# First stage of a three-stage decoder kernel rebuilt: moments by pairs of batches, rotation read from PSUM, tiles of 128 tokens, gate bias as a matmul

**Profiler page.** One profiled execution on the slowest core, in us unless ns is written; L12 is line 12 of the kernel. 1 busy time (PEld: TensorE's weight loads), 2 busy tenths in 40 slices (PEclk: granted clock), 3 DMA queues, 4 the chain that ended last, 5 costly groups with the idle time before them and its releaser, 6 DMA issues.

```text
span 795.3 us, 17775 instructions
## 1 busy us (share of the span) xinstructions
PE 692.3 (87%) x6438; PEld 424.0 (53%) x6438; DVE 564.0 (71%) x1061; ACT 485.9 (61%) x1222; POOL 462.7 (58%) x515
## 2 busy tenths in 40 slices
PE   0679976779899999999999999999989979889986
PEld 0345532445566566567567566567546555544543
DVE  4789992555785785696596597488476798767664
ACT  1334651434478487487487587578537789966633
POOL 2247844441377576586577578568535639876830
PEclk9989988779999999999999999999989999999999
DMA  8244626526443444444353353332241341000103
GB/s 256 101 138 139 205 71 158 124 66 107 108 61 84 116 66 98 109 68 95 94 90 92 89 90 89 80 78 72 53 150 43 88 116 55 28 28 15 42 25 113
DMA packets 81362, 73.53 MB, mean 92 GB/s; under 512 B 45757, under 2 KB 70478, under 8 KB 80124
## 3 DMA queue, kind: packets, MB, share of 16 engines
q1 hardware_dynamic: 81004, 71.93, 36.6%
q0 software_dynamic: 272, 0.47, 0.3%
HBM read 42.92 MB, written 9.24 MB: 66 GB/s over the span
## 4 chain that ended last, share of the span: by engine, by line
PE 58%; DVE 9%; POOL 7%; ACT 6%; issue 3%; DVEq 0%; ACTq 0%; POOLq 0%
PE b_ps L547 44%; PE b_ps L1532 3%; PE b_ps L1514 3%; PE b_ps L1544 2%; POOL b_pl L995 2%; ACT b_keys L1073 2%; DVE b_mx L1246 2%; DVE b_keys L1233 2%; PE b_ps L1546 1%; POOL b_keys L1035 1%; DVE b_self L1289 1%; DVE b_v L1422 1%; PE b_ps L1567 1%; POOL k_ch L1046 1%; POOL k_ch L1048 1%
## 5 line engine op out<-in xcount | busy, mean ns | idle before, releaser
L995 POOL TENSOR_TENSOR b_pl<-b_p,b_ph 128x300 f16<-128x300 f32 x256 | 193.0, 777 | 96.4 <-ACT b_ph L1100 96.4
L547 PE MATMUL b_ps<-k_xWkv,k_ch 128*128 128x512 f16 (+1 forms) x576 | 135.3, 386 | 8.9 <-DVE b_self L1223 7.9
L547 PE MATMUL b_ps<-k_ch,k_xWkv 128*128 128x361 f16 x768 | 132.8, 326 | 0.7 <-DVE b_self L1289 0.2
L1246 DVE TENSOR_REDUCE b_mx<-b_ps 100x1 f32<-100x722 f32 x128 | 114.9, 898 | 1.6 <-PE b_ps L1514 1.5
L1097 ACT ACTIVATE b_p<-b_ps 128x300 f32<-128x300 f32 x256 | 110.0, 430 | 9.5 <-PE b_ps L1532 8.8
L1100 ACT ACTIVATE b_ph<-b_ps 128x300 f16<-128x300 f32 x256 | 112.5, 439 | 0.0
L547 PEld LDWEIGHTS b_ps<-k_ch,k_xWkv 128*128 128x128 f16 x768 | 74.8, 100 | 45.0 <-issue 2.3
L547 PEld LDWEIGHTS b_ps<-k_xWkv,k_ch 128*128 128x128 f16 (+1 forms) x576 | 56.8, 103 | 69.3 <-DVE b_self L1223 8.4
L1239 DVE TENSOR_TENSOR b_v<-b_ps,b_v 128x512 f16<-128x512 f32 (+1 forms) x48 | 33.0, 690 | 79.8 <-ACT b_v L1082 79.8
L990 POOL TENSOR_TENSOR k_ch<-b_cst,k_ch 128x361 f16<-128x361 f32 x56 | 50.5, 904 | 66.4 <-ACT k_ch L1067 66.4
L1073 ACT ACTIVATE b_keys<-b_ps,cols 128x361 f16<-128x361 f32 x64 | 36.1, 564 | 80.5 <-PE b_ps L547 79.5
(11 more groups left out here) (272 smaller groups left out, 1472.8 us busy)
## 6 DMA issues: line engine op xcount, KB each, us to landing
b_kst<-b_keys SPq DMA_DIRECT2D x192, 90.2 KB, 2.2
b_cst<-in_ctx SPq DMA_DIRECT2D x56, 180.5 KB, 2.5
b_self<-q SPq DMA_DIRECT2D x24, 100.0 KB, 4.5
b_self<-k SPq DMA_DIRECT2D x24, 100.0 KB, 4.8
b_qst<-b_q SPq DMA_DIRECT2D x96, 25.0 KB, 1.9
b_self<-in_w_enc SPq DMA_DIRECT2D x4, 512.0 KB, 4.2
b_self<-in_w_dec SPq DMA_DIRECT2D x4, 512.0 KB, 3.8
v<-a_vbuf SPq DMA_DIRECT2D x8, 203.1 KB
```

The costliest lines, as they stand in the source:

```text
L547: mm = pe.matmul(out, stationary(a, c), moving(b, c), start=(start and i == 0), stop=(stop and i == len(steps) - 1))
L995: pool.tensor_tensor(pl[:, arg % 2, half, 0:T], p32[:, (2 * H * n + 2 * arg + t) % 3], ph[:, arg % 2, half, 0:T], ALU.subtract).then_inc(s ...
L1246: dve.tensor_reduce(mx[:, arg:arg + 1], ps[0:T, MX:MX + 2, 0:SH], AX.XY, ALU.max).then_inc(mx_done, 1)
```

**Timings so far.**

- median of 3 runs: 796.93 us (794.68 to 799.3)
- profiled execution, own time: 797.09 us
- its span: 795.3 us
- busy over the span: TensorE, VectorE, ScalarE, GpSimd: 692.3, 564.0, 485.9, 462.7 us
- mean granted clock of TensorE: 0.961
- busy in the first 200 us: TensorE, VectorE, ScalarE, GpSimd: 143.27, 135.13, 79.18, 87.11 us
- TensorE busy from 15 to 20, and from 20 to 25 us: 0.00, 2.08 us
- first work of the second stage: 130.14 us

**Task.**

```python
x = x + self_attention(layernorm(x), ...)       # x: (8, 100, 512) float32
x = x + cross_attention(layernorm(x), ctx, ...) # ctx: (8, 722, 512)
x = x + expert_ffn(layernorm(x), ...)
# self_attention, 16 heads of 32:
def proj(w, b):
    return (x @ w.T + b).reshape(Bx, Tx, H, HD).transpose(0, 2, 1, 3)
Q, K, V = (proj(wq, bq), proj(wk, bk), proj(wv, bv))
def rope(t):
    x1, x2 = (t[..., ::2], t[..., 1::2])
    t_rot = jnp.stack([-x2, x1], axis=-1).reshape(t.shape)
    return t * cos + t_rot * sin
Q, K = (rope(Q), rope(K))
pd = jax.nn.sigmoid(x.mean(axis=1) @ wd.T + bd)
log_decay = jnp.log(1.0 - jnp.exp2(-5.0 - 8.0 * pd))
gate = jax.nn.silu(x @ wg.T + bg)
```

**Change tried.** The moments are taken for two batches at a time. ScalarE computes the logarithm and the exponential for a start value, and VectorE adds one Newton step; ScalarE does the normalising. The rows of the query and key weights are laid out with even and odd places of each pair in separate items of 128, so that one rotation item is a pair of PSUM banks: VectorE reads the banks four times (bias and cosine or sine in one operation) and adds once, over 800 elements. ScalarE's copy, the shuffle and GpSimd's product with the cosine are gone. Values and gates come as seven tiles of up to 128 tokens. The gate's bias enters as a matmul ahead of the passes; tanh and the last product read PSUM, and the factor 1/WS moves to the second stage. Weights come in halves through six staging buffers in place of three whole ones, in the order of `ALLW`. Transposes, values and gates share banks 6 and 7 in turn. All engines follow one list, `ORDER_A`, which names the steps. The host also hands over `x` with tokens ahead of batches. The removed lines are those of the functions above; the core of what is added:

```diff
+ORDER_A = """
+    lx0 dec0 x0 lx1 l0 n0 n1 x1 l1 t0 l2 w0 l3 w1 n2 t1 l4 n3 t2 l5 w2 l6 V0 t3 lx2 w3 w4 V1 lx3 Vh0 Q0 w5 lc0 Q1 Vh1
+    x2 V2 x3 n4 l7 R0 Vh2 t4 H0 R1 Q2 n5 w6 n6 lc1 t5 l8 Q3 t6 n7 l9 V3 w7 t7 R2 l10 dec1 G0 Vh3 Q4 c0 dec2 H1 R3 l11
+    dec3 G1 w8 w9 dec4 H2 l12 Q5 Gh0 lc2 l13 H3 V4 Gh1 c1 R4 Vh4 V5 l14 Q6 G2 w10 l15 R5 l16 Q7 Vh5 H4 lc3 R6 Gh2 H5
+    c2 R7 H6 c3 G3 Gh3 G4 w11 w12 Gh4 l17 G5 w13 H7 Gh5 G6 V6 w14 w15 Gh6 w16 Vh6 dec5 w17
+""".split()
+WORDS_A = [(w.rstrip("0123456789"), int(w[len(w.rstrip("0123456789")):])) for w in ORDER_A]
+ALLW = ("wv", "wq", "wk", "wg", "xWk", "xWv", "xWq", "wo", "xWo")
+QK = [(w, j, hf) for hf in range(2) for w in range(2) for j in range(2)]
+NTILE = -(-TOK // P)
...
-        NST = 3
-        stage = sb("stage", [P, NST, C, E], F32)
+        NST = 6
+        stage = sb("stage", [P, NST, 2, E], F32)
...
+        turns = [s for s in WORDS_A if s[0] in ("n", "V", "G")]
+        bank_of = lambda task, arg: 6 + turns.index((task, arg)) % 2
...
+        def last_read(task, arg):
+            return {"n": (s_nlo, arg + 1), "V": (s_vlo, arg + 1), "G": (s_gout, arg + 1)}[task]
...
+        def piece(i):
+            name, cut = ALLW[i // 2], slice(2 * (i % 2), 2 * (i % 2) + 2)
+            return d["w"][name][:, cut], wsplit[name][:, :, cut]
...
+                if task == "lx":
+                    sp.dma_start(x[:, 2 * arg:2 * arg + 2], d["xt"][:, 2 * arg:2 * arg + 2]).then_inc(s_x[arg], 16)
+                elif task == "l":
+                    if arg >= NST:
+                        sp.wait_ge(s_wlo, arg - NST + 1)
+                    sp.dma_start(stage[:, arg % NST], piece(arg)[0]).then_inc(s_w[arg % NST], 16)
...
+                    w, j, hf = QK[arg]
+                    sp.wait_ge(s_qlo, arg + 1)
+                    for pl in range(2):
+                        sp.dma_start(qk_dram[w][pl, 2 * P * j:2 * P * (j + 1), hf * NT:(hf + 1) * NT]
+                                     .rearrange("(p a) t -> p a t", a=2), qhl[:, arg % 2, pl]).then_inc(s_qout[arg % 2], 16)
...
+                if task == "x":
+                    two = slice(2 * arg, 2 * arg + 2)
+                    act.wait_ge(s_mv, 2 * arg + 2)
+                    act.activation(ln[:, 0, two], mv[:, two, 1], ACT.Ln, bias=eps[:, 0:1]).then_inc(s_ln, 1)
+                    act.wait_ge(s_ln, 2 * arg + 1)
+                    act.activation(ln[:, 1, two], ln[:, 0, two], ACT.Exp, scale=-0.5).then_inc(s_ln, 1)
+                elif task == "n":
+                    act.wait_ge(s_rs, 4 * (arg // 2) + 4)
+                    if arg >= 2:
+                        act.wait_ge(s_tp, arg - 1)
+                    act.activation(ntok[:, arg % 2], x[:, arg], ACT.Identity, bias=ln[:, 4, arg:arg + 1],
+                                   scale=ln[:, 3, arg:arg + 1]).then_inc(s_ntok, 1)
...
+                    act.activation(gth[0:m, arg % 2], ps[0:m, bank_of("G", arg), :], ACT.Tanh, scale=0.5 / WS).then_inc(s_gth, 1)
...
+                    two = slice(2 * arg, 2 * arg + 2)
+                    v, y, t, r, m = mv[:, two, 1], ln[:, 1, two], ln[:, 2, two], ln[:, 3, two], ln[:, 4, two]
+                    dve.wait_ge(s_x[arg], 16)
+                    for b in range(2 * arg, 2 * arg + 2):
+                        dve.bn_stats(bnst[:, b], x[:, b]).then_inc(s_bn, 1)
+                    for b in range(2 * arg, 2 * arg + 2):
+                        dve.wait_ge(s_bn, b + 1)
+                        dve.bn_aggr(mv[:, b], bnst[:, b]).then_inc(s_mv, 1)
+                    dve.wait_ge(s_ln, 2 * arg + 2)
+                    dve.scalar_tensor_tensor(out=t, in0=v, scalar=EPS, in1=y, op0=ALU.add, op1=ALU.mult).then_inc(s_rs, 1)
+                    dve.wait_ge(s_rs, 4 * arg + 1)
+                    dve.scalar_tensor_tensor(out=t, in0=t, scalar=-0.5, in1=y, op0=ALU.mult, op1=ALU.mult).then_inc(s_rs, 1)
+                    dve.wait_ge(s_rs, 4 * arg + 2)
+                    dve.scalar_tensor_tensor(out=r, in0=t, scalar=1.5, in1=y, op0=ALU.add, op1=ALU.mult).then_inc(s_rs, 1)
+                    dve.wait_ge(s_rs, 4 * arg + 3)
+                    dve.scalar_tensor_tensor(out=m, in0=mv[:, two, 0], scalar=-1.0, in1=r, op0=ALU.mult,
+                                             op1=ALU.mult).then_inc(s_rs, 1)
...
+                elif task == "R":
+                    w, j, hf = QK[arg]
+                    at = w * C + 2 * j
+                    dve.wait_ge(s_qk, arg + 1)
+                    dve.wait_ge(s_bg, 1)
+                    if arg >= 1:
+                        dve.wait_ge(s_rot, arg)
+                    for i, (out, src, table) in enumerate(((qa[:, 0], 0, 0), (qa[:, 1], 1, 2), (qb[:, 0], 1, 1), (qb[:, 1], 0, 3))):
+                        ins = dve.scalar_tensor_tensor(
+                            out=out.rearrange("p (b t) -> p b t", t=T),
+                            in0=ps[:, 2 + 2 * (arg % 2) + src, 0:NT].rearrange("p (b t) -> p b t", t=T),
+                            scalar=keep.cols[:, at + src:at + src + 1],
+                            in1=rope[:, table, None, :].broadcast_to((P, HALF, T)), op0=ALU.add, op1=ALU.mult)
+                    ins.then_inc(s_mul, 1)
+                    dve.wait_ge(s_mul, arg + 1)
+                    if arg >= 2:
+                        dve.wait_ge(s_qlo, arg - 1)
+                    dve.tensor_tensor(qrot[:, arg % 2], qa[:, :, :], qb[:, :, :], ALU.add).then_inc(s_rot, 1)
+                elif task == "Vh":
+                    m = rows_of(arg)
+                    dve.wait_ge(s_vhi, arg + 1)
+                    dve.tensor_tensor(vbuf[0:m, arg % 2, :, HD + 1:VW], ps[0:m, bank_of("V", arg), :].rearrange("t (h w) -> t h w", w=HD),
+                                      vbuf[0:m, arg % 2, :, 0:HD], ALU.subtract).then_inc(s_vlo, 1)
+                elif task == "Gh":
+                    m = rows_of(arg)
+                    dve.wait_ge(s_gth, arg + 1)
+                    if arg >= 2:
+                        dve.wait_ge(s_gst[arg % 2], 16 * (arg // 2))
+                    dve.scalar_tensor_tensor(out=gout[0:m, arg % 2], in0=gth[0:m, arg % 2], scalar=1.0,
+                                             in1=ps[0:m, bank_of("G", arg), :], op0=ALU.add, op1=ALU.mult).then_inc(s_gout, 1)
...
+            for task, arg in WORDS_A:
+                if task in ("n", "V", "G"):
+                    bank, at = bank_of(task, arg), turns.index((task, arg))
+                    if at >= 2:
+                        s, value = last_read(*turns[at - 2])
+                        pe.wait_ge(s, value)
+                if task == "n":
+                    pe.wait_ge(s_ntok, arg + 1)
+                    for c in range(C):
+                        mm = pe.transpose(ps[:, bank, c * T:(c + 1) * T], ntok[:, arg % 2, c * P:(c + 1) * P], keep.ident[0:T, 0:T])
+                    mm.then_inc(s_tp, 1)
+                elif task == "Q":
+                    w, j, hf = QK[arg]
+                    name = ("wq", "wk")[w]
+                    if arg >= 2:
+                        pe.wait_ge(s_mul, arg - 1)
+                    pe.wait_ge(s_wlo, weights_in(name))
+                    pe.wait_ge(s_nlo, HALF * (hf + 1))
+                    for a in range(2):
+                        mm = passes(pe, ps[:, 2 + 2 * (arg % 2) + a, 0:NT],
+                                    lambda pl, c: wa[name][:, pl, c, (2 * j + a) * P:(2 * j + a + 1) * P],
+                                    lambda pl, c: nT[:, pl, c, hf * NT:(hf + 1) * NT])
+                    mm.then_inc(s_qk, 1)
+                elif task in ("V", "G"):
+                    m, name = rows_of(arg), {"V": "wv", "G": "wg"}[task]
+                    pe.wait_ge(s_wlo, weights_in(name))
+                    pe.wait_ge(s_nlo, min(B, -(-(P * arg + m) // T)))
+                    if task == "G":
+                        pe.wait_ge(s_initd, 4)
+                        pe.wait_ge(s_bg, 3)
+                        pe.matmul(ps[0:m, bank, :], two_ones[:, 0:m], bg[:, :], start=True, stop=False)
+                    passes(pe, ps[0:m, bank, :], lambda pl, c: nT[:, pl, c, P * arg:P * arg + m], lambda pl, c: wa[name][:, pl, c, :],
+                           start=(task == "V")).then_inc({"V": s_v, "G": s_g}[task], 1)
...
+    apart = lambda v: np.concatenate([v[a + k:a + 2 * P:2] for a in range(0, E, 2 * P) for k in range(2)], axis=0)
+    out = {"x": f32["x"], "xt": np.ascontiguousarray(f32["x"].transpose(1, 0, 2)), **shapes_only_constants()}
```

More of the change, by code:

```diff
@@ L114, in phase_a @@
         wsplit = {**wa, **keep.wb}
-        nT = sb("nT", [P, 2, C, TOKP], F16)
+        nT = sb("nT", [P, 2, C, TOK], F16)
         ntok = sb("ntok", [T, 2, E], F32)
@@ L118, in phase_a @@
         mv = sb("mv", [T, B, 2], F32)
-        ve = sb("ve", [T, B], F32)
-        rstd = sb("rstd", [T, B], F32)
-        scr = sb("scr", [T, B], F32)
+        ln = sb("ln", [T, 5, B], F32)
+        eps = sb("eps", [T, 1], F32)
         cst = sb("cst", [P, 2, S], F32)
[L123 to L134, removed]
```

(174 more changed lines are left out.)

263 lines of the change are left out of this document (43 added, 220 removed).

**Estimate beforehand.** VectorE and TensorE together were taken to bound the first stage; their reduced work, 84 and about 83 us, and an earlier start end it near 100 to 104 instead of 130 us, giving 771 us, range 761 to 783.

**After the run.** The kernel now needs 3.1% less time.

The kernel after takes 771.12 us (median of 4 runs, 769.61 to 774.41) against 796.3 us before (median of 4). The ratio is 0.9685, with a 95% interval of 0.9642 to 0.9728: 3.15% faster, 25 us. The forecast was 771 us, 761 to 783. The profiled span went from 795.3 to 769.3 us.

The account below looks back on a forecast made before the run.

Parts of the forecast that it names:

- the head start: At the first stage's start, moments taken by pairs let TensorE's first transpose begin near 10 us, first projections some 10 us sooner.
- All of the gain lies in the first stage: Nothing of stage two starts before 130.14 us, so shortening stage one, to near 100 to 104 us, comes off the whole.
- VectorE's sum: In the first stage, VectorE's savings on rotation, gate, normalising, square root and values come to some 19 us off about 103.
- The one for the square root: In the first stage, the reciprocal square root by Newton steps gives VectorE about 2 us.
- TensorE: 24 matmuls fewer: In the first stage, TensorE loses 24 matmuls, 5.6 us, and gains seven bias matmuls, about 1.5 us.
- The gate's bias: In the first stage's gate, VectorE's bias pass of 5.4 us goes; seven bias matmuls cost TensorE about 1.5 us.
- The strongest way to the other side: In the first stage, fixed order makes engines wait for each other; stage ends near 131 us, about 801 us; slower: 0.02.

**Why the prediction was right in its total, and where a step was wrong.**

The main cause: in the old first stage TensorE was held up by VectorE; in the new one VectorE's work is 22.1 us smaller (77.94 in place of 100.03 us) and TensorE works from 25 to 100 us without a break, where the old stage left it 11.4 us of waits between its first and last projection. The largest part that was tested is the rotation: with the old rotation put back into the new kernel it took 784.34 us in place of 771.12, 11.5 us more by the ratios, VectorE was busy for 29.56 of the 30 us from 80 to 110, and TensorE idled again. That rotation also puts 8.9 us on ScalarE and 17.9 on GpSimd, so VectorE's load was not varied alone. Normalising on ScalarE and the new order of steps were not undone by themselves; what they bring is not shown. The total came out at 771 in part by luck: the head start was put 5.7 us too high, and a clock term of about 5 us was missing.

- **All of the gain lies in the first stage.** Right. Stage two starts 26.7 us sooner (103.41 us in place of 130.14), and what follows is as long as before within 0.7 us. The forecast had the end of the stage at 100 to 104 us.
- **VectorE's sum, 19 us less.** Right in kind, 3 us too small. The terms that it lists (6.5 for the rotation, 5.4 for the gate's bias pass, 3.7 for its last product, 5.0 for normalising, 2 for the reciprocal square root, 0.7 for a tile of values) add up to about 23, not 19. The one for the square root is wrong: the chain of small operations takes about 2.5 us in both kernels. The rotation was put at 32 us and measured 28.4. The operations from PSUM took 624 ns each where 560 were estimated, and the additions 1.23 us where 1.8 were. The latter price had been read from means of the kernel before, in which many operations ran beside GpSimd's. There, one addition of 400 elements takes 0.58 us with GpSimd idle (at 35.63 us) and 1.20 beside it (at 39.76). In the kernel after the median addition of 800 takes 0.99 us and the longest 2.32. The Trainium skill, page "SBUF — State Buffer", section "Who interferes with whom", says that a `tensor_tensor` with both inputs in SBUF contends with GpSimd's reads; these two durations agree. GpSimd's busy time in the stage fell from 57.79 to 26.01 us; 23.2 of that is its product with the cosine, which is gone.
- **TensorE: 24 matmuls fewer, seven for the bias more, about 4 us less.** Right in kind. With values and gates in eight tiles of 100 tokens again, 24 matmuls of 512 columns and a bias matmul more, the new kernel took 777.64 us, 5.6 us more by the ratios. What the tiles are worth depends on the kernel: 24 more matmuls in the old one made it 3 us faster (794.95 us in place of 797.71), since TensorE idled 4.5 us behind them for VectorE.
- **The start, "near 10 us", with projections "some 10 us sooner".** This step failed. The first transpose came at 17.77 us (20.76 before) and the first projection 4.35 us sooner. The moments are indeed taken by pairs, but the new list puts the scaling of the bias columns ahead of them on VectorE, and that waits for the constants until 12.60 us. The step overlooked this one word of the list. With that word moved back, the first transpose came at 9.56 us, the first projection at 17.32 (11.8 us sooner than in the old kernel), and the kernel took 764.07 us in place of 771.12. The head start was worth what the step said; the change did not contain it.
- **What made up for it: the clock.** The forecast had no term for it: it put TensorE's work at about 83 us, and that measured 79.0. The old stage had a granted clock of 0.50 (1.2 GHz) from 41 to 47 and from 106 to 112 us, behind TensorE's waits of 4.6 and 4.5 us; the new one has no such stretch. The same 192 matmuls of the queries and keys took 33.6 us in place of 40.5, 6.9 us less. About 5 us of this are a gain of the stage; the rest is a slow start that both kernels have and that in the new one falls on the values. The overstated start (about 5.7 us) and this missing term cancel nearly, which is why the total came out at 771. The Trainium skill, page "TensorE: Matmul & The Clock Gate", section "HAM oscillation — how this bites in real kernels", tells of kernels whose clock falls in the pauses of TensorE. The old kernel's rows agree. The old kernel with 24 matmuls more shows the converse for the second of the two stretches: no pause there, and a clock of 1.00 from 100 to 125 us.
- **The gate's bias.** Forecast as a relief of VectorE. Put into the old kernel alone, the gate's part (bias by matmul, tanh and last product from PSUM) brought 5.7 us (792.09 us in place of 797.71), part of it by the clock: TensorE's wait of 4.5 us shrank to 1.2, and no stretch at 0.50 followed. With the bias pass put back on VectorE in the new kernel it took 781.18 us, 9.4 us more by the ratios, though VectorE's work grew by 5.3 us only; TensorE waited 5.6 us for the shared bank, at the end of a chain that began with ScalarE's wait of 4.35 us for a store. How much of the loss is the place that I gave the pass in the order stays open.
- **The strongest way to the other side, engines waiting in a ring around the shared banks.** It did not come about in the change itself: TensorE has no wait between its first and last projection. It can come about: with the bias pass back on VectorE there were waits of this kind, and 781.18 us.

The parts, 11.5 for the rotation, 5.6 for the tiles, about 4.35 for the start and 5.7 for the gate in the old kernel, sum to 27 us. The first two are known to about 4 us each. They are not independent, since each also buys back idle time and clock, so the nearness to 25 us is no proof of each.

**What to carry to other kernels.**

Ask of each engine what an added microsecond would cost: in the old stage TensorE was nearly as busy as VectorE, yet 5.1 us more work on it cost nothing; in the new one such work cost 5.6 us. A pause of TensorE can cost more than its length: behind the one of 4.5 us the clock was at 0.50, and 24 matmuls took 6.34 us in place of 4.23. So a relief of the other engine is worth the idle time and the slow matmuls after it. When all engines follow one list, read the first words of it for each engine: one small operation that waits for a late transfer, ahead of the work that all depends on, took 7 us here.

**What the runs showed that was not expected.**

- More work made a kernel faster, if by 0.4% only: 24 matmuls (5.1 us) ahead of a place where TensorE had idled for 4.5 us took it from 797.71 to 794.95 us, with the granted clock from 104 to 112 us at 1.00 in place of 0.66 and 0.50.
- The first projections were slow in both kernels, though the clock column reads 1.00 there: a matmul of 400 columns took 0.53 us in the old one, as at a granted clock of 0.50, and one of 512 columns 0.63 us in the new one; later ones take 0.33 and 0.38.
- VectorE's addition of two float32 operands from SBUF took 0.58 us for 400 elements alone and 1.20 beside GpSimd's work; the multiply-add that reads PSUM stayed between 612 and 634 ns in all 32 cases of the kernel after.
